# Two visits to the value products per attention head instead of three, the work around them laid out anew, and another order of output banks

**Trace summary.** How to read it: one execution, slowest core, us unless ns; L and a number is a source line. 1 busy time by engine, 2 the same in 40 slices (tenths; PEclk the granted TensorE clock), 3 DMA queues, 4 the chain that set the end, 5 groups by cost and what they waited for, 6 DMA issues and landing times.

```text
span 524.1 us, 6507 instructions; the slowest of 8 cores (521.7 to 524.1 us)
## 1 busy us (share of the span) xinstructions
PE 515.7 (98%) x2229; PEld 324.1 (62%) x2229; DVE 379.5 (72%) x583; ACT 299.0 (57%) x551; POOL 256.9 (49%) x144
## 2 busy tenths in 40 slices
PE   7999999999999999998999999999999999999997
PEld 5488666556655655544788875755566556555565
DVE  5768727886787688767782884588678867985963
ACT  2754579348845874671147736764686569546410
POOL 3810472965397548670062009376908790957000
PEclk9999999999999999998999999999999999999999
DMA  8120000100010100070141001010001000004104
GB/s 231 52 81 0 7 35 21 41 12 10 23 40 17 45 20 1 17 243 3 42 147 54 0 1 41 9 53 1 21 13 49 1 21 18 4 1 133 48 1 160
DMA packets 11264, 22.47 MB, mean 43 GB/s; under 512 B 2400, under 2 KB 5472, under 8 KB 11232
## 3 DMA queue, kind: packets, MB, share of 16 engines
q1 hardware_dynamic: 11088, 21.80, 13.2%
q10 hardware_dynamic: 144, 0.26, 0.1%
HBM read 14.71 MB, written 4.19 MB: 36 GB/s over the span
## 4 chain that ended last, share of the span: by engine, by line
PE 95%; DVE 2%; DMA 1%; issue 1%; ACT 0%; POOL 0%; SPq 0%; ACTq 0%; DVEq 0%; POOLq 0%
PE bank L1088 32%; PE bank L1275 22%; PE bank L1157 13%; PE bank L1259 12%; PE bank L1265 11%; PE bank L1119 3%; DMA x_res<-x 1%; PE bank L1174 1%; DVE recips L1040 1%; PE bank L1162 0%; DVE sum_dve L988 0%; PE bank L1182 0%; DVE stats L872 0%; PE bank L1197 0%; ACT probs L787 0%
## 5 line engine op out<-in xcount | busy, mean ns | idle before, releaser
L846 DVE TENSOR_REDUCE mx<-bank 128x1 f32<-128x512 f32 x256 | 161.9, 685 | 34.3 <-PE bank L1157 33.4
L787 ACT ACTIVATE probs<-bank 128x512 f32<-128x512 f32 x160 | 89.2, 600 | 68.9 <-PE bank L1265 64.1
L652 POOL TENSOR_TENSOR sum_pool<-sum_pool,probs 128x1024 f32<-128x1024 f32 x46 | 110.3, 2397 | 3.1
L1259 PE MATMUL bank<-q_hh,k_lh 128*128 128x512 f32 x256 | 105.1, 411 | 0.0
L1265 PE MATMUL bank<-q_lm,k_h 68*128 68x512 f32 x256 | 101.2, 395 | 0.0
L1157 PE MATMUL bank<-k_lh,q_hh 128*128 128x512 f32 x256 | 90.2, 411 | 0.0
L1275 PE MATMUL bank<-probs,v_sb 128*64 128x512 f32 x320 | 76.6, 602 | 0.0
L787 ACT ACTIVATE x_res<-bank 128x512 f32<-128x512 f32 x96 | 54.0, 599 | 35.9 <-PE bank L1265 35.3
L1259 PEld LDWEIGHTS bank<-q_hh,k_lh 128*128 128x128 f32 x256 | 48.4, 189 | 31.5 <-issue 10.6
L1157 PEld LDWEIGHTS bank<-k_lh,q_hh 128*128 128x128 f32 x256 | 46.2, 189 | 29.6 <-issue 9.0
L652 POOL TENSOR_TENSOR sum_pool<-sum_dve,probs 128x1024 f32<-128x1024 f32 x6 | 14.4, 2395 | 100.8 <-ACT probs L787 100.8
(11 more groups left out here) (90 smaller groups left out, 704.1 us busy)
## 6 DMA issues: line engine op xcount, KB each, us to landing
w_stage<-weights SPq DMA_DIRECT2D x15, 512.0 KB, 4.4
y<-x_res SPq DMA_DIRECT2D x16, 256.0 KB, 2.1
x_res<-x SPq DMA_DIRECT2D x7, 512.0 KB, 8.8
recips<-dens SPq DMA_DIRECT2D x96, 32.0 KB, 1.8
x_res<-y SPq DMA_DIRECT2D x4, 512.0 KB, 6.2
sum_pool<-weights SPq DMA_DIRECT2D x1, 512.0 KB, 11.0
x_res<-x ACTq DMA_DIRECT2D x1, 256.0 KB, 5.7
x_res<-x SPq DMA_DIRECT2D x1, 256.0 KB, 5.5
```

The source lines that it names most:

```text
L652: gp.tensor_tensor(sum_pool[:, :], (sum_dve if first else sum_pool)[:, :], probs_of(layer, h, tile)[:, :], ALU.add).then_inc(adds_pool, 1)
L787: sc.activation(probs_of(layer, h, j)[:, half_of(n)], bank[SCORE_BANKS[g % 3]][:, :], ACT.Exp, scale=SCALE).then_inc(exps_done, 1)
L846: v.reduce_max(mx[:, t, n:n + 1], ps[:, :], axis=AX.X).then_inc(dve_drained, 1)
L1259: mm(out, k_lh[s][:, keys], q_hh[s][:, half], start=True, stop=False)
```

**Old kernel.**

| | before |
|---|---|
| median of 3 runs (lowest to highest) | 526.4 us (525.86 to 526.49) |
| the profiled execution, its own time | 525.78 us |
| its span, slowest core (all cores) | 524.1 us (521.7 to 524.1) |
| granted TensorE clock | 0.997 on cores 0, 2, 5 (spans 524.1, 524.0, 523.5); 1.000 on the others (521.7 to 522.9) |
| PE busy | 515.7 us (98%) |
| DVE busy | 379.5 us (72%) |
| ACT, POOL busy | 299.0 (57%), 256.9 (49%) |
| chain that ended last | PE 95%, DVE 2%, DMA 1%, issue 1% |
| PE from one 128x128 product of 512 columns to the next, inside a run of them (starts) | 0.23 us |
| PE in 236 to 262 us (end of layer 0) | busy 24.59 of 26, clock 0.93 |
| PE in 55 to 236 us (heads of layer 0) | busy throughout, clock 1.00 |

**Computes.**

```python
x_norm = _group_norm(x, norm_w, norm_b)              # 512 channels, 1024 tokens
qkv = einsum('bchw,oc->bohw', x_norm, qkv_w) + qkv_b
q, k, v = 3 x (8 heads, 64, 1024)
attn = softmax(einsum('bhdi,bhdj->bhij', q * scale, k))
out = einsum('bhij,bhdj->bhdi', attn, v)
return x + einsum('bchw,oc->bohw', out, proj_w) + proj_b
```

**Change tried.** The value products are visited twice in a head, behind the scores of steps 2 and 6 (even heads) or 2 and 7 (odd heads), instead of three times (1, 4, 7); in the last head at 2 and 4 instead of 1 and 5. The strings that place M, R, Q, K, D, and VectorE's order, are rewritten. The normalization of a head now waits for its value products by name, and both pieces of the reciprocal wait for the copied denominators. The output tiles use the work bank in which head 6's denominator lies as their third bank, where it could be the first.

```diff
-EVEN_STEPS = ['MM,,,', 'MM,,M,D', 'M,M,M,', ',MM,M,', ',,,', 'MM,M,,M', 'M,,,R', ',,R,']
-ODD_STEPS = [',,,QQ', ',D,KK,', ',,M,M', ',M,M,', ',,MMM,', 'mM,,M,', 'R,M,M,M', 'm,M,M,R']
-LAST_STEPS = [",,,", ",,,", ",,,", ",,,", ",D,,", ",,,", ",,,", ",,,"]
+EVEN_STEPS = ['MM,,,M', 'M,M,,M', ',DMM,M,', 'M,M,,', 'M,MM,,', 'M,M,,', ',,RR,', ',,,']
+ODD_STEPS = [',,QD,K', ',,,Q', 'K,,M,MMM', ',,M,M', 'm,,,', ',M,m,', 'MM,,,RmM', 'M,M,m,R']
+LAST_STEPS = [',,,', ',,,', ',,,', ',,,', ',,,', 'D,,,', ',,,', ',,,']
...
-OUT_BANK = dict(zip(OUT_ITEMS, [W0, W1, W2, S0, S1, S2, W0, W1]))
+DEN_BANK = PLACES["den", LAST - 1, 0]
+OTHER_BANKS = [b for b in WORK_BANKS if b != DEN_BANK]
+OUT_BANK = dict(zip(OUT_ITEMS, OTHER_BANKS + [DEN_BANK] + SCORE_BANKS + [W0, W1]))
...
-VALUES_AT = ((1, 4, 7), (1, 4, 7))
-LAST_VALUES_AT = (1, 5)
+VALUES_AT = ((2, 6), (2, 7))
+LAST_VALUES_AT = (2, 4)
...
-O_LOW_AT = {(2, JT - 1): 0, (4, JT - 1): 1, (LAST, 3): 2}
+O_LOW_AT = {(3, 0): 0, (4, 7): 1, (LAST, 3): 2}
...
-DVE_AT = ({(1, 3): "a", (2, 3): "b", (4, 2): "0", (4, 9): "1", (6, 1): "n"}, {(0, 3): "0", (0, 9): "1", (1, 1): "a", (4, 2): "n"})
+DVE_AT = ({(2, 0): "a", (2, 3): "1", (2, 5): "0", (6, 4): "b", (6, 5): "n"}, {(0, 1): "1", (0, 4): "0", (1, 6): "a", (2, 2): "n"})
...
             def reciprocal(layer, h, piece):
-                if piece == 0:
-
-                    dve.wait_ge(act_drained, upto("act", layer, ("den", h, 0)))
+                dve.wait_ge(act_drained, upto("act", layer, ("den", h, 0)))
...
             def normalize(layer, h):
 
+                if h != LAST:
+                    dve.wait_ge(values_used, steps(layer, h, JT - 1))
                 if h == LAST:
```

**Predicted.** TensorE, 98% busy, was taken to bound the kernel. The terms summed as 526.4 - 2.6 - 5 + 1.2 + 3 + 1 = 524.0 us; with half of the last two, 522.1 us was likeliest, range 518.8 to 525.6.

**After the run.** The kernel now needs 1.7% more time.

The changed kernel takes 535.45 us (median of 4 runs, 534.5 to 537.18) against 526.34 us: a ratio of 1.0172, 95% interval 1.0148 to 1.0196. It is slower by 9 us.

The account below looks back on a forecast made before the run.

Parts of the forecast that it names:

- TensorE bounds the kernel: Whole kernel: TensorE is 98% busy, and only what shortens its list or makes it wait moves the end.
- The bank order ends a 1.41 us wait: Behind layer 0's heads: the new bank order ends TensorE's idle time and half-clock products, counted as 2.6 us saved.
- Fourteen visits to the value products fewer: Both layers: 24 to 17 visits per layer saves 14 times 0.35, 5 us; even heads' denominators' own switches add 1.2 us.
- Even heads wait 0.5 us for the sixteen maxima: Before RR of step 6: VectorE needs about 14.5 us, TensorE some 14.0; 0.5 us in six heads, 3 us added.
- In odd heads the denominator moves a step forward: Odd heads: GpSimd needs six additions of 2.4 us, sometimes a weight split; perhaps 1 us in some, 1 us in all.
- The way to the other side: VectorE or GpSimd 1 us more behind in each of fourteen heads, clock falling after: 530 us; chance of slower 0.09.

**Why the prediction was wrong.**

The forecast was 522.1 us (518.8 to 525.6), faster; measured were 535.45 us, a ratio of 1.0172 (1.0148 to 1.0196).

The main cause: in the odd heads, the product that makes the denominator of the head before was moved forward by a whole step, to where GpSimd is not yet done with the sum that it needs. TensorE stood there six times for 6.9 us in all (1.7 us at the longest). When GpSimd's last addition in the even heads before them was cut to 64 of 1024 columns (their denominators then leave out most of one key tile), with every instruction left in place, the ratio fell from 1.0172 to 1.005, by 6.4 us, and the odd heads took 32.5 us each instead of 33.5 (34.3 in head 1). The second cause: in head 6, VectorE's second addition, which GpSimd waits for, was put at step 6. Moved to step 3, alone, it took the ratio from 1.0172 to 1.0108, with intervals that just overlap; on top of the shortened addition it took it from 1.005 to 0.9956, about 5 us, with intervals far apart. The traces account for 2 to 4 us of this on each core (3.7 to 5.3 us less at the end of layer 0, 0.8 us more in each head 6); the rest is open.

Point by point:

- *TensorE bounds the kernel, and only its list or its waits move the end.* Right. Its busy time stayed (515.7 and 514.6 us), and its idle time grew from 8.4 to 19.4 us.
- *The bank order ends a 1.41 us wait behind layer 0's heads and the slow products after it, 2.6 us.* The wait went. With the visits alone changed and the old bank order kept, TensorE still waited for a reciprocal (1.1 us in two waits). From head 7 to the next layer's head 0 the kernel before took 82.3 us, and the changed one with head 6's addition moved to step 3 took 81.8, in which one key tile more (0.85 us) is multiplied: about 1.3 us, and 2.8 on the cores that had had the slow products (83.8). In the changed kernel as it stands another wait, 2.3 us at the last denominator, followed by half-speed products, took its place.
- *Fourteen visits to the value products fewer are worth 0.35 us each, 5 us, and even heads' denominators then pay six times 0.2 us.* Right in sign, too large. With no wait at the denominators heads 0 to 6 took 169.7 us per layer against 171.5; 0.85 us of this is a key tile that moved into head 7. So some 1 us per layer or 2 us in all, not 3.8. The missing half is in the odd heads: even heads became 0.2 to 0.3 us shorter beside the tile that left them, as forecast or better, but odd heads, 32.5 us against 31.7, are longer by just the tile that came in and saved nothing. Why is open.
- *Even heads wait 0.5 us for the sixteen maxima, 3 us in all.* This did not happen: they took 18.4 us, 1.1 less than before, 0.85 by a tile fewer. The margin was thin: in head 6 of layer 0 the row of maxima was ready at 222.95 us and TensorE took it at 223.19. With the second addition among the maxima that head took 19.3 us.
- *In odd heads the denominator moves a step forward while GpSimd still adds, 1 us in all after slack.* This is the step that failed. The mechanism was named, sized at a seventh of what it cost, and then halved in the sum. The numbers were there: in the kernel before, GpSimd finished head 0's sum 1.7 us before the product came (76.3 and 78.0 us), and the new place is one projection (2.7 us) and one pair of score products (0.5 us) earlier. In the changed kernel, counted from the start of head 0, TensorE came to it 4.2 us earlier and GpSimd's sum only 1.0 us, so a margin of 1.7 us became a wait of 1.5 to 1.7. In heads 3 and 5 the wait was 0.9 us.
- *The late second addition of head 6* had no term at all, though it stands in the diff. It starts GpSimd 14.4 us after the head's start instead of 9.0; in layer 0, where GpSimd also splits weights, the last denominator then came 2.3 us late, and in layer 1 it did not.
- *The way to the other side: VectorE or GpSimd falls behind by 1 us in each of fourteen heads and the clock falls after the waits, 530 us.* It was GpSimd, in six heads, by 6.9 us in all, and at the end of layer 0, the one place of these where the clock fell; the measured time is 5 us beyond even that.

A rival that had to be ruled out is that with fewer visits VectorE is simply too full in the odd heads. As the change stands it is not, as the shortened addition shows. But two other placements that were tried gained nothing. With the denominator one step later the wait on GpSimd was gone and the kernel took 536.58 us (ratio 1.0172): the reciprocals' DMAs landed too late for the normalization, VectorE stood still, and TensorE ran out of banks. With the normalization moved behind the maxima as well, it took 537.41 us (1.021): then its 1.40 us fell where TensorE needed three banks within two steps. And the two visits alone, with the old layout, took 571.47 us (1.0831), with TensorE waiting 13.4 us for work banks behind VectorE's normalization. A likely reason, read from the order of the work and not tried by itself: while TensorE is at the value products, 2.7 us for three key tiles, it fills no work bank, and VectorE can catch up; before there were three such stretches in each of heads 0 to 6, and now there are two.

**What to carry to other kernels.**

When the bound engine's list is reordered, take each product that reads another engine's result and subtract: when is the result ready, when will the product now be reached. A margin of 1.7 us does not stand a move of 3.2 us, and a "perhaps 1 us" in six places is worth that subtraction. Stretches in which the bound engine needs nothing from others are slack for the others; merging them saves switches and can move that slack away from where it was used (here this is read from the order of the work). And where an order links three engines in a chain (sum, denominator, reciprocal, DMA, normalization), try a repair by shortening one link with all in place before moving any: it told the cause in one run, where moving the denominator, and then the normalization with it, had only exchanged the wait.

**What the runs showed of the hardware.**

After some waits of 1.4 to 2.3 us TensorE's products start 0.43 us apart instead of 0.23, the lower of its two clock levels (1.2 instead of 2.4 GHz); the granted clock was 0.70 in one such stretch of 5 us. The length of the wait alone does not decide it. The 1.4 us wait at the end of layer 0 before the change was followed by slow products on two of eight cores. Behind the 2.2 to 2.3 us wait there after the change, five cores took 87.0 to 87.1 us for the stretch and three 85.5. And behind the waits of 1.7 us at the denominators the products were 0.23 us apart on all eight. As the slowest core counts, one core on which the clock falls is enough. The Trainium skill, "TensorE: Matmul & The Clock Gate", section "HAM oscillation — how this bites in real kernels", describes such falls to 1.2 GHz behind idle stretches. The traces agree in part: where the clock fell, a wait stood before it, but most of these waits were followed by no fall.

VectorE's 128x1024 addition took 1.22 us alone, and 2.69 and 3.29 us beside GpSimd's, of which the last two took 6.55 us instead of 4.85. The first of the two began 0.8 us into an addition of GpSimd that kept its 2.36 us, and ended 1.1 us after it, so the engine that came second paid. The Trainium skill, "GPSIMD Engine Reference", section "1. Specifications", says that the two engines share SBUF interfaces and contend when a VectorE instruction has two SBUF inputs; these additions have two, and the trace agrees. So an addition that comes late on GpSimd can slow down what it already delays.
